# An attention and mixture-of-experts kernel: fills in bands, routing shares applied at the end, key products on ScalarE, and the last reads and stores on two queues

## The diff under test

The fills of `xs` go by bands: fill i covers the i-th 128 rows of all eight experts' sections, and the scatters of a group of two batches wait only for the two fills of their band. The routing share of each row is no longer carried in the row (which has 257 words instead of 258) nor applied to an expert's output; it is kept in `share` and applied by two VectorE operations per batch in the last stage, in place of one GpSimd and one VectorE addition. The key products move from GpSimd to ScalarE, as two activations per batch. Four heads' deviations instead of two come from ScalarE rather than from GpSimd's power. The last stage's reads of `ys` and stores of the result go through SyncE's queue for even batches and ScalarE's for odd ones. The orders of the steps on all engines are drawn up anew.

```diff
-XW = E + 2
-FILLS = 10
+XW = E + 1
+FILLS = 2 * (B // 2)
...
-EARLY = 2
-END = 905
+EARLY = 4
+END = 900
...
-SP_AT = dict(dn=[52], up=[61, 69, 90, 107], mrow=[68, 126, 294], ex=[75, 117, 127, 135], Z=[83, 93, 100, 110, 144,
-             151, 158, 176, 207, 214, 233, 264, 307, 314, 321, 327], fill=[164, 183, 195, 221, 240, 252, 270, 282,
-             295, 334], dx=[346, 353, 359, 365], xg=[602, 605, 608, 611, 614, 617, 620, 623, 626, 629, 632, 635, 661,
...
+SP_AT = dict(up=[52, 77, 83, 114], ex=[58, 67, 131, 159], mrow=[76, 130, 181], Z=[87, 93, 100, 107, 146, 168, 174,
+             200, 215, 232, 262, 283, 290, 302, 314, 338], dx=[117, 123, 139, 152], dn=[182], fill=[248, 269, 352,
+             368, 424, 440, 488, 504], xg=[599, 602, 605, 608, 611, 614, 617, 620, 623, 626, 629, 632, 659, 669, 678,
...
             def fill(i):
-                lo, hi = FILL * i // FILLS, FILL * (i + 1) // FILLS
+                g, k = divmod(i, 2)
                 if i == 0:
                     sp.wait_ge(pool_const, 6)
-                sp.dma_start(xs[lo * P:hi * P].rearrange("(i p) c -> p i c", p=P),
-                             pad[:, :].unsqueeze(1).to_broadcast([P, hi - lo, XW])).then_inc(filled, 16)
+                sp.dma_start(xs[0:NEX * CAP].rearrange("(e t p) c -> t p e c", p=P, t=CAP // P)[i],
+                             pad[:, :].unsqueeze(1).to_broadcast([P, NEX, XW])).then_inc(filled[g], 16)
+                if i == FILLS - 1:
+                    sp.dma_start(xs[NEX * CAP:FILL * P], pad[:, :]).then_inc(filled[g], 16)
...
-            for b in range(B):
+            for b in range(0, B, 2):
                 sp.dma_start(yt[:, b], ys.rearrange("(c b p) e -> b p c e", c=2, b=B)[b]).then_inc(yt_in[b], 16)
-            for b in range(B):
+            for b in range(0, B, 2):
                 sp.wait_ge(o_ok, b + 1)
                 sp.dma_start(out[b], o_sb[:, b, :]).then_inc(stored, 16)
...
             def row_weights(g):
...
-                if g >= 2:
-                    pool.wait_ge(xs_in[g - 2], 2 * GB * 16)
-                pool.tensor_copy(xrow[:, q0:q0 + GB, :, E].bitcast(I32), tok[:, b0:b0 + GB, :])
...
-                    last = pool.tensor_tensor(xrow[:, q0:q0 + GB, c, E + 1], part[:, :, 0], part[:, :, 1], ALU.add)
+                    last = pool.tensor_tensor(share[:, b0:b0 + GB, c], part[:, :, 0], part[:, :, 1], ALU.add)
...
             def rows_out(g):
-                if g == 0:
-                    pool.wait_ge(filled, 16 * FILLS)
-                pool.wait_ge(weight_ok, g + 1)
+                pool.wait_ge(filled[g], 48 if g == NG - 1 else 32)
+                b0, q0 = GB * g, GB * (g % 2)
+                if g >= 2:
+                    pool.wait_ge(xs_in[g - 2], 2 * GB * 16)
+                pool.wait_ge(slot_ok, g + 1)
+                pool.tensor_copy(xrow[:, q0:q0 + GB, :, E].bitcast(I32), tok[:, b0:b0 + GB, :]).then_inc(tok_ok, 1)
+                pool.wait_ge(tok_ok, g + 1)
...
+            def key_parities(b):                  # on ScalarE
+                if b == 0:
+                    act.wait_ge(in_const, 16)
+                act.wait_ge(in_k[b], 16)
+                for e in range(2):
+                    last = act.activation(kT[:, b, e].rearrange("p c s -> p (c s)"), k_sb[:, b].rearrange("p c s -> p (c s)"),
+                                          ACT.Copy, scale=par[:, e:e + 1])
+                last.then_inc(kT_ok, 1)
...
+            for i in range(YR):                   # ScalarE, after its last step
+                act.wait_ge(ys_in[i], 16 * ((NT - 1 - i) // YR + 1))
+            for b in range(1, B, 2):
+                act.dma_start(yt[:, b], ys.rearrange("(c b p) e -> b p c e", c=2, b=B)[b]).then_inc(yt_in[b], 16)
+            for b in range(1, B, 2):
+                act.wait_ge(o_ok, b + 1)
+                act.dma_start(out[b], o_sb[:, b, :]).then_inc(stored_odd, 16)
...
             def expert_out(j):
-                dve.tensor_scalar(y_ex[:, j % YR, :], pM[:, 0:E], xg[:, j % XR, E + 1:E + 2], None,
-                                  ALU.mult).then_inc(ey_ok, 1)
+                dve.tensor_copy(y_ex[:, j % YR, :], pM[:, 0:E]).then_inc(ey_ok, 1)
             def final_out(b):
-                dve.wait_ge(pair_ok, b + 1)
+                if b == 0:
+                    dve.wait_ge(weight_ok, NG)
+                dve.wait_ge(yt_in[b], 16)
                 dve.wait_ge(y_ok, b + 1)
-                dve.tensor_tensor(o_sb[:, b, :], y_sb[:, b, :], yt[:, b, 0], ALU.add).then_inc(o_ok, 1)
+                dve.scalar_tensor_tensor(out=y_sb[:, b, :], in0=yt[:, b, 0], scalar=share[:, b, 0:1], in1=y_sb[:, b, :],
+                                         op0=ALU.mult, op1=ALU.add).then_inc(added, 1)
+                dve.wait_ge(added, b + 1)
+                dve.scalar_tensor_tensor(out=o_sb[:, b, :], in0=yt[:, b, 1], scalar=share[:, b, 1:2], in1=y_sb[:, b, :],
+                                         op0=ALU.mult, op1=ALU.add).then_inc(o_ok, 1)
...
```

More of the change, by code:

```diff
@@ L91 @@
-SP_AT = dict(dn=[52], up=[61, 69, 90, 107], mrow=[68, 126, 294], ex=[75, 117, 127, 135], Z=[83, 93, 100, 110, 144,
-             151, 158, 176, 207, 214, 233, 264, 307, 314, 321, 327], fill=[164, 183, 195, 221, 240, 252, 270, 282,
-             295, 334], dx=[346, 353, 359, 365], xg=[602, 605, 608, 611, 614, 617, 620, 623, 626, 629, 632, 635, 661,
-             670, 680, 689, 698, 708, 717, 727, 736, 746, 755], yt=[864, 867, 870, 873, 876, 879, 882, 885])
+EARLY = 4
+END = 900
+PE_AT = dict(qk_cols=[23, 27, 51, 53, 59, 60, 91, 93], scores=[29, 128, 148, 170, 188, 202, 219, 234, 249, 267, 287,
+             318, 337, 352, 367, 390], gates=[37, 75, 113], gate_cols=[89, 160, 182], outputs=[136, 156, 166, 196,
+             211, 227, 257, 261, 282, 297, 310, 333, 376, 378, 418, 420], wmax=[140, 200], o_cols=[183, 215, 245,
+             278, 314, 372, 399, 469], x2_cols=[277, 295, 362, 386, 452, 453, 532, 534], logits=[303, 413, 462, 540],
+             up=[304, 327, 342, 356, 381, 387, 401, 407, 422, 439, 463, 471, 486, 500, 506, 518, 523, 541, 557, 562,
+             572, 581, 586, 611], places=[326, 435, 478, 556], down=[347, 363, 395, 414, 428, 431, 455, 458, 474,
+             479, 482, 511, 529, 536, 544, 548, 551, 567, 577, 591, 595, 602, 606, 625], xt=[610, 615, 620, 629, 639,
+             648, 657, 667, 676, 686, 695, 705, 714, 724, 733, 742, 752, 761, 771, 780, 790, 799, 809], eup=[616,
+             621, 630, 640, 649, 659, 668, 677, 687, 696, 706, 715, 725, 734, 743, 753, 762, 772, 781, 791, 800, 810,
+             818], ht=[628, 638, 647, 656, 666, 675, 685, 694, 704, 713, 723, 732, 741, 751, 760, 770, 779, 789, 798,
+             808, 817, 826, 834], edn=[634, 643, 653, 662, 672, 681, 691, 700, 710, 719, 728, 738, 747, 757, 766,
+             776, 785, 794, 804, 813, 822, 831, 838])
@@ new lines @@
+ACT_AT = dict(parity=[20, 23, 28, 33, 36, 39, 42, 46], qk_cols=[27, 31, 57, 58, 62, 63, 95, 96], logs=[52, 90, 151],
+              gate_cols=[98, 174, 185], decays=[111, 121, 131, 141, 175, 193, 203, 226, 246, 260, 290, 308, 324, 345,
+              350, 374], decays2=[116, 126, 136, 146, 180, 198, 210, 231, 251, 265, 295, 315, 340, 355, 361, 383],
+              whi=[156, 158, 164, 167, 169, 172, 215, 401, 409, 416, 425, 436, 463, 483], outputs=[161, 208, 242,
+              275, 304, 368, 396, 460], heads=[189, 222, 256, 284, 320, 379, 447, 472], norms=[236, 238, 278, 288,
+              329, 388, 459, 479], scales=[240, 244, 282, 302], xhi=[270, 273, 313, 338, 393, 443, 523, 528],
+              x2_cols=[279, 300, 366, 398, 454, 457, 535, 537], tanh=[330, 336, 370, 372, 389, 391, 408, 423, 446,
+              451, 470, 476, 492, 507, 512, 526, 530, 549, 563, 569, 578, 587, 592, 615], route=[332, 432, 480, 546],
+              xt=[612, 617, 623, 632, 641, 651, 660, 669, 679, 688, 698, 707, 717, 726, 736, 745, 754, 764, 773, 783,
+              792, 802, 811], etanh=[621, 626, 635, 645, 654, 663, 673, 682, 692, 701, 711, 720, 730, 739, 748, 758,
+              767, 777, 786, 796, 805, 815, 823], ht=[630, 640, 649, 658, 668, 677, 687, 696, 706, 715, 725, 734,
+              743, 753, 762, 772, 781, 791, 800, 809, 819, 828, 836])
@@ new lines @@
+DVE_AT = dict(stats=[14, 16, 26, 35, 38, 40, 46, 48], xn=[21, 24, 33, 43, 54, 56, 78, 82], means=[30, 32, 74, 76, 80,
+              84, 88, 90], gates=[58, 97, 165], wmax=[85, 92, 113, 127, 129, 135, 153, 187], gate_w=[118],
+              scores=[121, 142, 160, 181, 197, 212, 228, 243, 262, 282, 300, 327, 346, 361, 384, 398], wscales=[147,
+              203], wlo=[193, 209, 217, 220, 223, 226], norms=[233, 234, 270, 287, 326, 383, 454, 477],
+              variances=[237, 239, 279, 289, 334, 391, 462, 482], residual=[249, 255, 292, 320, 369, 414, 490, 507],
+              x2=[267, 268, 308, 332, 390, 433, 521, 523], xlo=[273, 276, 358, 367, 407, 447, 528, 531], route=[306,
```

(52 more changed lines are left out.)

## The program it belongs to

```python
x = x + mlstm(layernorm(x), ctx, ctx)   # 16 heads of 16; C = (q k^T / 4) * D, D = exp(decays - row maximum)
xn = layernorm(x)                       # 1024 tokens of 256
probs = softmax(xn @ gate_w.T)          # 8 experts, the best 2 kept
y  = sum over the 2: prob * (silu(xn @ fc1.T) * (xn @ fc2.T)) @ proj.T             # 176 features each
y += sigmoid(xn @ shared_gate_w.T) * (silu(xn @ s1.T) * (xn @ s2.T)) @ sproj.T     # 704 features
x = x + y
```

## Baseline

| | |
|---|---|
| median of 3 runs | 242.24 us |
| profiled execution, its span | 240.4 us, 238.6 us |
| PE, DVE, ACT, POOL busy | 75%, 68%, 54%, 60% |
| mean granted TensorE clock | 0.811 of full speed |
| DMA, mean over the span | 163 GB/s |
| chain that ended last | PE 36%, DVE 22%, POOL 21%, issue 8%, DMA 7% |
| fills of `xs` (from `pad`) | 5 of 903 KB and 5 of 774 KB |
| reads of Z rows | 16 of 512 KB |
| last reads of `ys` | 8 of 256 KB |

### Profiler output for the unedited kernel

The page is one execution under the profiler, slowest core; times in us unless marked ns, Lnnn a source line. Parts: engine busy times, 40 slices in busy tenths (PEclk is TensorE's granted clock), DMA queues, the critical chain, the costliest instruction groups (busy, mean ns, idle before and its releaser), DMA issues.

```text
span 238.6 us, 4917 instructions
## 1 busy us (share of the span) xinstructions
PE 179.9 (75%) x1505; PEld 139.3 (58%) x1505; DVE 162.3 (68%) x413; ACT 129.1 (54%) x352; POOL 143.0 (60%) x197
## 2 busy tenths in 40 slices
PE   0867589679569596699899959886999999997000
PEld 0635457457457475487587838764687888885000
DVE  2789686998575999969998798872345545543034
ACT  2132397797866899788697304212465565552000
POOL 6889951320786898689678987740034444444264
PEclk9976655555555779799999988998899999999755
DMA  6999974699999879820001000223433333110295
GB/s 204 356 280 351 404 298 173 207 281 252 257 315 280 236 270 278 318 91 0 3 0 65 29 0 22 69 90 86 115 110 113 113 95 112 45 68 22 62 282 184
DMA packets 28409, 38.98 MB, mean 163 GB/s; under 512 B 3036, under 2 KB 21344, under 8 KB 28384
## 3 DMA queue, kind: packets, MB, share of 16 engines
q1 hardware_dynamic: 25504, 33.60, 45.5%
q0 software_dynamic: 1872, 4.22, 5.1%
q10 hardware_dynamic: 1008, 0.85, 1.3%
HBM read 24.68 MB, written 14.89 MB: 166 GB/s over the span
## 4 chain that ended last, share of the span: by engine, by line
PE 36%; DVE 22%; POOL 21%; issue 8%; DMA 7%; ACT 3%; SPq 1%; ACTq 1%; DVEq 0%; POOLq 0%
PE pQ L1284 9%; PE pM L1306 8%; PE pQ L1161 7%; DVE Z L864 6%; POOL xs L526 5%; POOL kT L446 3%; PE pT L1266 2%; POOL hst L505 2%; DMA Z<-ys 2%; PE pO L1177 2%; ACT Z L626 2%; DMA bias_sb<-bias_g 2%; PE pU L1243 2%; DVE x_sb L888 2%; POOL rstd L441 1%
## 5 line engine op out<-in xcount | busy, mean ns | idle before, releaser
L533 POOL DMA_INDIRECT ys<-w_ex,kT x23 | 22.6, 983 | 41.8 <-DVE w_ex L1035 41.8
L626 ACT ACTIVATE Z<-Z,a_tm 128x128 f32<-128x128 f32 x128 | 39.3, 388 | 5.6 <-POOL Z L495 5.6
L1243 PE MATMUL pU<-x2T,up 128*128 128x256 f16 x264 | 34.6, 289 | 9.7 <-DVE w_up L1006 9.7
L1243 PEld LDWEIGHTS pU<-x2T,up 128*128 128x128 f16 x264 | 26.2, 103 | 16.4 <-DVE w_up L1006 7.0
L1161 PE MATMUL pQ<-q_sb,kT 32*128 32x128 f32 x256 | 28.3, 384 | 9.3 <-DVE Z L864 9.3
L1161 PEld LDWEIGHTS pQ<-q_sb,kT 32*128 32x128 f32 x256 | 24.3, 277 | 14.5 <-issue 8.5
L495 POOL TENSOR_SCALAR_AFFINE_SELECT Z<-Z 128x1024 f32<-128x1024 f32 x16 | 17.9, 1120 | 16.3 <-DMA Z<-m_rows 16.3
L864 DVE SCALAR_TENSOR_TENSOR Z<-pQ,Z 128x512 f32<-128x512 f32 x32 | 20.5, 683 | 9.3 <-PE pQ L1161 6.0
L1024 DVE SCALAR_TENSOR_TENSOR w_ex<-w_ex,pQ 128x176 f32<-128x176 f32 x23 | 7.8, 338 | 26.8 <-ACT w_ex L717 26.8
L1284 PE MATMUL pQ<-ex,w_ex 128*128 x138 | 25.3, 321 | 0.8 <-issue 0.8
L1257 PE MATMUL pD<-w_dn,w_up 128*128 128x256 f32 (+1 forms) x96 | 25.5, 399 | 0.0
(11 more groups left out here) (172 smaller groups left out, 376.9 us busy)
## 6 DMA issues: line engine op xcount, KB each, us to landing
Z<-m_rows SPq DMA_DIRECT2D x16, 512.0 KB, 5.4
xs<-pad SPq DMA_DIRECT2D x5, 903.0 KB, 8.9
xs<-pad SPq DMA_DIRECT2D x5, 774.0 KB, 8.6
kT<-xs SPq DMA_DIRECT2D x23, 129.0 KB, 2.1
w_ex<-up_ex SPq DMA_DIRECT2D x4, 704.0 KB, 7.7
wd_ex<-down_ex SPq DMA_DIRECT2D x4, 512.0 KB, 8.9
Z<-ys SPq DMA_DIRECT2D x8, 256.0 KB, 5.0
x_sb<-x SPq DMA_DIRECT2D x8, 128.0 KB, 4.3
```

The lines of the kernel that those rows point to most:

```text
L533: pool.indirect_dma_start(out=ys[:, :], out_offset=bass.IndirectOffsetOnAxis(ap=to, axis=0), in_=y_ex[:, j % YR, :], in_offset=None, bound ...
L626: last = act.activation(Z[:, n % ZB, i, :], Z[:, n % ZB, i, :], ACT.Exp, bias=a_tm[:, h:h + 1], scale=-1.0)
L1243: last = pe.matmul(pU[n % 2][:, w * TOK:(w + 1) * TOK], up16[:, c, a, w, kk, :], x2T[:, g % 2, part_x, kk, :], start=(kk == 0 and i == 0), ...
```

## Timing with the edit

The edit cost 3.9% of the run time.

The kernel after the change takes 251.0 us (median of 4 runs, 248.32 to 251.66), against 241.75 us for the kernel before in the same comparison: a ratio of 1.0392, 95% interval 1.0335 to 1.0449. It is slower by about 4%. The profiled span is 249.6 us against 238.6.

What follows compares the result with a forecast made beforehand. Before the experts, turns between DMA, GpSimd, ScalarE and VectorE were taken to bound the kernel more than one engine. Savings of 5 + 1 + 1 + 2.5 = 9.5 us took 242.2 to 232.7; predicted 233 us, range 226 to 240.

Steps and rivals of the forecast that it cites:

- the rest goes out when the engines fall idle: Fills of xs: two of eight (2.1 MB) precede the last Z read; the others follow on idle DMA engines (0.21 and less).
- The Z rows term (5 us): Before the experts, 60 to 80 us: fewer fills ahead of Z reads save 5 of VectorE's 6.8 us idle time.
- The rival in the prediction: Before the experts: half-clock PE and VectorE become the limit, only tail and a little routing fall, ending at 239 us.
- Key products (1 us): Opening: moving the key products (8 of 1.04 us) from GpSimd to ScalarE shortens it by perhaps 1 us.
- Routing shares (1 us): Path to the scatters: without routing shares only the 0.66 us copy of 2.8 us stays; 1 us counted.
- The end (2.5 us): Last stage: two queues for reads gain perhaps 0.5 us, two VectorE operations replacing GpSimd's pair sums 2 us.
- the old hand-over: Last stage before the change: GpSimd pair sums (0.72 and 1.01 us) and hand-over to VectorE, replaced by two VectorE operations.

## Looking back

### Why the prediction was wrong

**What was forecast.** 233 us (226 to 240) from 242, by four terms: Z rows sooner because most of the fills leave the Z reads' way (5 us), the key products off GpSimd (1), the routing shares off the path to the scatters (1), and a shorter end (2.5). Slower by over 2% had a chance of 0.05. Measured: 251.0 us.

**The step that failed: "the rest goes out when the engines fall idle".** The forecast sent two of the eight fills ahead of the last Z read and the other six behind it. It took a fill in bands (128 rows in each of the eight experts' sections) to cost the DMA engines what a fill in slabs of neighbouring rows costs, and it priced at nothing what else has to land while the six go out. In the order of a band fill's access pattern neighbouring packets step from one expert's section to the next, 1,052,672 bytes or 1 MiB and 4 KiB. The mean packet of a fill took 103 ns, against 57 ns before, and the DMA engines, busy all the time from 100 to 130 us, moved 142 to 196 GB/s. Moving the sections 128 rows further apart, to 1,184,256 bytes, and nothing else, brought the packet to 59 ns, the median time from a fill's issue to its landing from 22.1 to 12.3 us, and the kernel from 251.0 to 236.2 us. That is the main cause of the measured outcome: the distance between the sections. It is not that six fills go out in a row: the first two, which stand between Z reads, had packets just as slow (105 ns).

**How it came to the end.** The six fills behind the last Z read kept the engines full from 91.5 to 140.5 us. The first group's scatters, put in there, took up to 14.1 us to land, and ScalarE, which needs that group's buffer for the rows of batch 4, waited 11.2 us; TensorE then did 1.86 us of work between 110 and 120 us. With a third group of buffers, so that ScalarE need not wait, and the fills as slow as ever, the kernel took 239.0 us: 12 us hang on this one wait. So it takes both, slow fills and a scatter that something waits for; either remedy alone removes the loss. A stall came earlier, too: the second fill went out just ahead of a Z read, which then took 16.6 us to land, and TensorE was busy 2.08 us from 80 to 90 us. With the sections further apart the same read took 9.5 us, so a part of its time is the place behind a fill. The two fills ahead of the last Z read, counted as a relief beside nine, held the Z rows up longer than the nine had: from 30 to 100 us the masks waited 32.5 us for Z rows instead of 16.3.

**The Z rows term (5 us).** Its direction was right, but hardly any of it reached the end. Even with the slow fills the last score product, VectorE's work on the last Z rows, started at 107.0 us instead of 117.9. With the sections 1152 rows apart it started 17 us earlier than before (100.8), yet the experts' first transposition only 2.0 us earlier (162.45 against 164.44). Between the two the chain of that run holds a scatter of 9.0 us and the routing of the later batches; what the rest goes to was not taken apart. The rival in the prediction, that TensorE at half clock and VectorE would take over as the limit and the kernel end at 239, is not what made it slower. It is not refuted for the sections further apart: there TensorE is busy 9.51 of 10 us from 60 to 70 us at a granted clock of 0.50.

**Key products (1 us).** Not contradicted, but not shown: the first mask starts at 25.8 us instead of 26.9, and in the six other runs with the same opening anywhere from 25.3 to 27.0.

**Routing shares (1 us).** The path became shorter as forecast: from the last group's slots (its rows' places in `xs`) to its first scatter 1.05 us (163.4 to 164.45) instead of 2.84 (150.92 to 153.76). How much of that reaches the end no run shows.

**The end (2.5 us).** From the first read of the last stage to the end of the span it is 13.4 us (236.21 to 249.59) instead of 14.35 (224.25 to 238.60): 1.0 us. The forecast read the old hand-over, 231.78 to 235.37, as what follows the last landing. But 231.71 is the landing of the fifth read of eight; the last lands at 233.83, 4.8 us ahead of the end, and in the kernel after it is 4.7 us (244.87 to 249.59). The forecast also left one VectorE pair behind the last landing. But the pairs take 0.92 us each, eight in a row from 240.02 to 247.44 us, start only at the first landing, and so run 2.6 us beyond the last landing. In the kernel after the first landing and VectorE's eight pairs set the end, so bringing the last reads in still sooner would not help it.

**Sum.** With only the distance changed the kernel is 1.6% faster than before (ratio 0.9843, 0.9762 to 0.9925), 236.2 us against the forecast 233. That lies inside the range, but not for the reasons given: between the two profiled executions (238.60 and 234.06 us) 2.0 us come before the experts, where 7 were forecast, 1.2 in the experts, where none were, and 1.35 at the end. The distance took 15 us away. With ten slabs of neighbouring rows at their old places and all else changed, the kernel took 243.9 us, so bands in their new places pay 7.7 us once their addresses are right. Two readings were a little off and change nothing: the old fills are 8.6 MB, not 8.4, and the DMA share stays at 0.21 and less only from 100 to 150 us (0.24 from 150 to 160).

The Trainium skill, in "DMA: Bandwidth & Descriptors", section "Latency and other measured facts", reports HBM copies that slow down when partitions' rows lie 2 to 8 MiB apart, and says 4 KiB of padding on a 4 MiB pitch restored the full rate. This case agrees that the distance matters, with 251.0 against 236.2 us for the same bytes, but differs on the padding: 4, 8 and 12 KiB beyond whole MiB were all slow here, with packets of 1028 bytes, and 132.5 KiB were not. The layouts differ as well: here the large distance lies between packets of one partition, and the partitions' rows are neighbours. The page calls the cause, aliasing of memory channels, an inference; no run here shows it.

### What to carry to other kernels

When a transfer is cut another way, the order of its packets in DRAM is a new cost, even with equal bytes and packet sizes: compare the time of a packet and the GB/s at full share with those of the old pattern (landing times also hold the wait behind earlier transfers). Where a layout puts sections about 1 MiB apart, try another pitch; 132.5 KiB beyond 1 MiB was enough here, 4 to 12 KiB were not, and nothing between was tried. Before moving traffic into a quiet stretch, list what else must land there and who waits on it; here the wait for the scatters out of a double buffer turned slow background writes into 12 us. Where a step ends with a chain of small operations on one engine, as here with eight pairs of 0.92 us, see whether the chain outlasts the transfers before splitting these over more queues.

### What the runs showed of the hardware

- Writes of 1028-byte packets whose neighbours lie 4 to 12 KiB beyond a whole number of MiB apart took 103 to 117 ns each in the mean, against 59 ns at 132.5 KiB beyond, with the DMA engines full. At 1,052,672 bytes 6.45 MB took 49.0 us (132 GB/s), at 1,184,256 bytes 27.6 us (234 GB/s).
- How far off is far enough stays open, and so does the unit. If what counts is how far the distance lies beyond a whole number of some unit, the unit is not 128 KiB or a part of it: the fast distance is only 4.5 KiB beyond nine times 128 KiB. 1 MiB, 512 KiB and 256 KiB all fit these runs.
- The slowness spreads over the shared engines: a Z read of 512 KB right behind such a fill took 16.6 us, and a scatter of 128 rows among such fills 14.1 us. Beside fills with their sections 1152 rows apart, the same two took 9.5 and 9.0 us.
- Cutting the fills into one section each, so that neighbouring packets of a DMA lie 131,584 bytes apart, gave only part of the rate back (164 GB/s, 80 ns a packet), with 239.7 us. In slabs of neighbouring rows, with packets as far apart, a packet took 65 ns; what makes the difference stays open.
